# Two GpSimd subtractions of 1024 columns written as two of 512: attention and mixture-of-experts block on one core

## The chip, the cores and the metric

The kernel runs on one core of a Trainium2 chip. A core has a matrix engine (TensorE, PE in the profile), VectorE (DVE), ScalarE (ACT), GpSimd (POOL), SyncE (SP), which issues DMA transfers, and 16 DMA engines. The metric is the device time of one execution in microseconds, lower is better. The engines run their own instruction streams in order and meet only at semaphores.

## The reference

`x` is (4, 1024, 128) in float32. The block is:

```
x = x + layernorm(attention(layernorm(x)))      # own layernorm inside, 16 heads of 64, latents of 64, rotary embedding
x = x + layernorm(moe(layernorm(x)))            # 8 experts, hidden size 256, top 2 of each token
```

Attention projects the normalised rows to a 64-wide latent for queries and one for keys and values, from there to 16 heads, rotates queries and keys, and takes a plain softmax over all 1024 keys. The router takes a softmax over the experts' logits, picks two experts and weighs them with a second softmax. Everything is wanted to float32's accuracy, or near it.

## The kernel before

To keep accuracy with 16-bit matmuls, a float32 value is carried as two parts: a high part (its rounded or cut 16-bit form) and a low part (the value less its high part, in float16). Making low parts is work for VectorE and GpSimd, and two of the GpSimd helpers that make them are what the diff touches.

**Groups and steps.** Attention is 32 groups (4 batches by 8 pairs of heads, numbered from 0), each of 16 steps. In a step TensorE makes two tiles of scores, 128 keys by 512 queries each (L853, L855), ScalarE takes their exponents into the step's `probs` buffer of 128 by 1024 (L1129), and somebody makes `probs_lo`, the low part of the exponents, float32 less the top half of its bits. Three steps later TensorE multiplies both parts with the values (`values`, L874 to L878: the wait for the low part is at its start). There are four `probs` and `probs_lo` buffers, so low parts can be at most that far behind.

**Who makes the low parts.** VectorE makes them in steps 2, 4, 6, 8, 10 and 12 of a group (`low`, L1442), GpSimd in the other ten (`low`, L1852). In the last two groups VectorE has ten of the sixteen. Each engine does the step's work one step later. In all, 200 are on VectorE and 312 on GpSimd.

**What else GpSimd does in a group.** For the group after next: four rotary subtractions of 512 columns in steps 3, 5, 7 and 9 (`rope_add`, L1836), and two low parts of the rotated queries and keys, 1024 columns each, in steps 11 and 13 (`low_rotated`, L1846; in group 1 alone the data lies in two buffers, and two instructions of 512 do it, L1844). For the group before: two additions to the output sum in steps 10 and 14 (L1861). In groups 4, 8 and 16 it also centres and scales the next batch's rows (`normalise_batch`, L1881 and L1884, 512 columns each), and in groups 11, 19 and 27 the rows for the experts (`normalise_input`, L1891, L1894). From the end of group 29 it also issues the indirect DMAs that send each token's row to its experts' slots (`send`, L1899), 48 of them between its other work, and these must all have landed before the experts' phase can load its first unit.

**What VectorE does in a group.** 16 scans that take each query's maximum (L1421, the result frees one of three PSUM banks that TensorE's side work goes round), the rotary products (L1404, L1409), the difference of keys (L1413), its six low parts, the division by the softmax's sum (L1450, L1452) and the low part of the attention rows (L1434). In the groups after a batch it also does that batch's residual, statistics and routing: small instructions on a few columns (L1546 to L1622). The routing of the third batch ends in `place` (L1607 to L1625), which gives every token its slot and releases the sends.

**After attention** comes the experts' phase: units of 256 slots are loaded, multiplied and stored (L961, L984), tokens are fetched back and the last norm is taken. The last batch is routed inside that phase.

The order of instructions on each engine is written out by hand by step and group; no scheduler moves anything.

Of the kernel before, what the change touches and what calls it, by code (L numbers as in the profile page):

```python
# [9 lines left out]
BF16 = mybir.dt.bfloat16  # L10
U32 = mybir.dt.uint32
I32 = mybir.dt.int32
ALU = mybir.AluOpType
# [13 lines left out]
HALF = 512  # L27
CHUNKS = S // HALF
# [175 lines left out]
def program(nc, x, w_pairs, w_out, w_down, ln_scale, ln_bias, router, w_gate, w_up, w_dn,  # L204
            rope_cos, rope_sin, identity, expert_rows, expert_ids, out):
    with ExitStack() as ctx:
# [3 lines left out]
        def sem(name):  # L210
            return ctx.enter_context(nc.semaphore(name))
# [101 lines left out]
        with ExitStack() as phase:  # L313
            def sb1(name, shape, dt=F32):
                return sb(name, shape, dt, phase)
# [11 lines left out]
            rot = [sb1(f"rot{i}", [P, S]) for i in range(2)]  # L327
# [4 lines left out]
            qk_hi = [[sb1(f"qk_hi{p}{i}", [P, S], F16) for i in range(2)] for p in range(2)]  # L332
            qk_lo = [[sb1(f"qk_lo{p}{i}", [P, S], F16) for i in range(2)] for p in range(2)]
# [8 lines left out]
            probs_lo = [sb1(f"probs_lo{i}", [P, 2, HALF], F16) for i in range(4)]  # L342
# [52 lines left out]
        def rotated(n, a, t):  # L395

            return rot_second[a][t] if n == 1 else rot[a][:, t * HALF:(t + 1) * HALF]
# [49 lines left out]
        lo_dve, lo_pool = sem("lo_dve"), sem("lo_pool")  # L447
# [1383 lines left out]
        def _(pool):  # L1831
# [6 lines left out]
            def low_rotated(n, a):  # L1838
                par = n % 2
                pool.wait_ge(qk_hi_done, 4 * n + (4 - 2 * a))  # L1840
                if n == 1:
                    for t in range(CHUNKS):
                        cols = slice(t * HALF, (t + 1) * HALF)
                        last = pool.tensor_tensor(qk_lo[par][a][:, cols], rotated(n, a, t), qk_hi[par][a][:, cols], ALU.subtract)  # L1844
                else:
                    last = pool.tensor_tensor(qk_lo[par][a][:], rot[a][:], qk_hi[par][a][:], ALU.subtract)  # L1846
                last.then_inc(qk_lo_done, 1)

            def low(g, s):
                pool.wait_ge(probs_done, g * KEY_TILES + (2 * s + 2))  # L1850
                p = probs[s % 4][:].rearrange("p a n -> p (a n)")
                pool.tensor_tensor(probs_lo[s % 4][:].rearrange("p a n -> p (a n)"), p,  # L1852
                                   p.bitcast(BF16).rearrange("p (n two) -> p n two", two=2)[:, :, 1],
                                   ALU.subtract).then_inc(lo_pool, 1)

            def add_projected(m, c):
                b = batch_of(m)
# [202 lines left out]
```

## Time and profile before

| | us |
|---|---|
| median of 3 runs | 1638.31 (1634.99 to 1638.36) |
| the profiled execution | 1630.24 |
| its span, first to last instruction | 1628.5 |

| engine | busy us | share of the span |
|---|---|---|
| TensorE matmul | 1378.4 | 85% |
| GpSimd | 1278.0 | 78% |
| VectorE | 1179.2 | 72% |
| ScalarE | 1106.2 | 68% |

Matmuls are pipelined and their ends modelled, so TensorE's share says that it nearly always has something in hand, not that it is at its peak. The attention stage lasts from about 54.5 to 1349 us, 40 us a group on average; the fastest groups take 37 us, the slowest over 46. In most of that stretch all four engines are over 70% busy, and each feeds the next within a few microseconds, so what counts is who waits for whom at the end of a step, and how much time an instruction has to spare before it is waited for.

### The profile page before, as it was taken

To read this page: it belongs to the slowest core of one execution; us is meant where nothing else is said; L and a number is where in the kernel's file an instruction comes from. 1 tells how busy PE (TensorE), PEld (TensorE's weight loads), DVE (VectorE), ACT (ScalarE), POOL (GpSimd) and SP (SyncE) were. 2 spreads that over 40 slices of the span, in tenths; PEclk is the share of its full clock that TensorE was granted. 3 is DMA by queue.
4 is the path that set the end of the run, shared out by engine and by line. 5 is a ranking of instruction groups with operands and counts; after the bars stand their busy time and mean duration, and the time that the engine had idled before them with its cause. 6 is when DMAs were issued, how large, how long until landed. Compare 5 with 4: busy or idle time off the path is not lost. (4 is left out here: it accounts for less than half of the span.)

```text
span 1628.5 us, 45320 instructions
## 1 busy us (share of the span) xinstructions
PE 1378.4 (85%) x17750; PEld 893.2 (55%) x17750; DVE 1179.2 (72%) x2692; ACT 1106.2 (68%) x2136; POOL 1278.0 (78%) x777
## 2 busy tenths in 40 slices
PE   4899999999999999999999999999998867864150
PEld 1366666665556556656565566655655545753040
DVE  7788777778887887788878877778788775451046
ACT  2778777787778777777777677777776653652055
POOL 5588998889889889898898788988977885455703
PEclk7899999999999999999999999999999998997575
DMA  5333333432332232323322323223224213222222
GB/s 176 101 105 111 114 108 106 120 80 73 80 86 72 73 99 73 79 73 86 86 68 72 85 73 80 76 76 84 68 73 160 68 40 100 79 82 83 58 59 76
DMA packets 111233, 140.88 MB, mean 87 GB/s; under 512 B 17712, under 2 KB 59952, under 8 KB 110640
## 3 DMA queue, kind: packets, MB, share of 16 engines
q1 hardware_dynamic: 106928, 129.60, 28.7%
q0 software_dynamic: 4096, 8.40, 1.8%
q8 instruction: 144, 2.36, 0.6%
q14 instruction: 65, 0.53, 0.1%
HBM read 23.50 MB, written 19.92 MB: 27 GB/s over the span
## 5 line engine op out<-in xcount | busy, mean ns | idle before, releaser
L1129 ACT ACTIVATE probs<-psum 128x512 f32<-128x512 f32 x1024 | 613.7, 601 | 201.8 <-PE psum L855 189.7
L1852 POOL TENSOR_TENSOR probs_lo<-probs 128x1024 f16<-128x1024 f32 x312 | 641.6, 2066 | 131.0 <-ACT probs L1129 130.3
L1421 DVE CUSTOM_DVE_ANT_0 scan_out<-psum,ahead 128x512 f16<-128x512 f32 x512 | 348.3, 686 | 213.4 <-PE psum L753 192.8
L874 PE MATMUL psum<-cv,probs 128*128 128x66 f16 x4096 | 480.1, 193 | 25.0 <-POOL probs_lo L1852 24.4
L876 PE MATMUL psum<-cv,probs 128*128 128x64 f16 x4096 | 479.6, 194 | 0.0
L878 PE MATMUL psum<-cv,probs_lo 128*128 128x66 f16 x4096 | 478.5, 193 | 0.0
L876 PEld LDWEIGHTS psum<-cv,probs 128*128 128x128 bf16 x4096 | 382.6, 98 | 110.6 <-issue 3.8
L874 PEld LDWEIGHTS psum<-cv,probs 128*128 128x128 bf16 x4096 | 387.6, 98 | 86.3 <-POOL probs_lo L1852 19.5
L855 PE MATMUL psum<-q_max,k_ones 65*128 65x512 f16 x1024 | 392.7, 384 | 0.0
L853 PE MATMUL psum<-q_both,k_twice 128*128 128x512 f16 x1024 | 390.8, 382 | 0.7 <-issue 0.6
L878 PEld LDWEIGHTS psum<-cv,probs_lo 128*128 128x128 f16 x4096 | 382.2, 99 | 0.0
L1442 DVE TENSOR_TENSOR probs_lo<-probs 128x1024 f16<-128x1024 f32 x200 | 327.2, 1637 | 1.9 <-ACT probs L1129 1.1
L1113 ACT ACTIVATE ahead<-psum 128x512 f32<-128x512 f32 x512 | 304.5, 595 | 31.0 <-PE psum L753 30.6
L753 PE MATMUL psum<-k_diff,q_lone 128*128 128x512 f16 x512 | 197.8, 386 | 38.8 <-DVE max_all L1421 16.9
L753 PE MATMUL psum<-qk_hi,q_lone 128*128 128x512 f16 x512 | 196.5, 384 | 5.8 <-DVE max_all L1421 2.6
L1836 POOL TENSOR_TENSOR rot<-rot,t_swapped 128x512 f32<-128x512 f32 x122 | 160.3, 1314 | 41.5 <-DMA t_swapped<-t_sin 41.2
L1846 POOL TENSOR_TENSOR qk_lo<-rot,qk_hi 128x1024 f16<-128x1024 f32 x62 | 165.1, 2663 | 0.0
L855 PEld LDWEIGHTS psum<-q_max,k_ones 65*128 65x128 f16 x1024 | 99.8, 97 | 85.2 <-issue 2.5
L853 PEld LDWEIGHTS psum<-q_both,k_twice 128*128 128x128 f16 x1024 | 100.8, 98 | 81.9 <-issue 3.9
L753 PEld LDWEIGHTS psum<-k_diff,q_lone 128*128 128x128 f16 x512 | 50.8, 99 | 120.3 <-DVE max_all L1421 29.1
L1904 POOL DMA_INDIRECT y_got<-slots_out,slot_of x64 | 60.7, 949 | 60.6 <-DMA slots_out<-y_sb 41.2
L1706 DVE TENSOR_TENSOR fuse<-psum,act_sb 128x512 f32<-128x512 f32 x46 | 31.7, 689 | 105.4 <-remote 47.4
(214 smaller groups left out, 2013.5 us busy)
## 6 DMA issues: line engine op xcount, KB each, us to landing
t_swapped<-t_sin SPq DMA_DIRECT2D x248, 128.0 KB, 2.0
k_twice<-qk_hi SPq DMA_DIRECT2D x128, 128.0 KB
q_lone<-qk_hi SPq DMA_DIRECT2D x64, 128.0 KB, 2.3
q_both<-qk_hi SPq DMA_DIRECT2D x64, 128.0 KB
q_both<-qk_lo SPq DMA_DIRECT2D x64, 128.0 KB
q_max<-qk_hi SPq DMA_DIRECT2D x64, 128.0 KB
k_ones<-qk_lo SPq DMA_DIRECT2D x64, 128.0 KB
z_unit<-slots_in SPq DMA_DIRECT2D x46, 128.0 KB, 2.4
```

What stands on the lines that cost most here:

```text
L753: pe.matmul(dst, q_lone[n % 2][a][:, t * P:(t + 1) * P], keys, start=True, stop=True).then_inc(done, 1)
L853: pe.matmul(score_ps[at], k_twice[par][h][:, k0:k0 + P], q_both[par][h][:, qh * HALF:(qh + 1) * HALF], start=True, stop=False)
L855: mm = pe.matmul(score_ps[at], k_ones[h][:, k0:k0 + P], q_max[h][:, qh * HALF:(qh + 1) * HALF], start=False, stop=True)
L874: pe.matmul(acc, high[:, q * P:(q + 1) * P, 1], v[:, 0:VLO], start=opens, stop=False, skip_group_check=True)
L876: pe.matmul(acc[:, 0:DH], high[:, q * P:(q + 1) * P, 1], v[:, VLO:VW], start=False, stop=False, skip_group_check=True)
L878: mm = pe.matmul(acc, probs_lo[t % 4][:, i, q * P:(q + 1) * P], v[:, 0:VLO], start=False, stop=kp == 3 and i == 1, skip_group_check=True)
L1113: act.activation(ahead[m % 2][:], bank[BANK_OF["diff", n, m]], ACT.Relu).then_inc(ahead_done, 1)
L1129: act.activation(probs[s % 4][:, i, :], score_ps[tile % SCORE_BANKS], ACT.Exp, scale=SCALE).then_inc(probs_done, 1)
L1421: dve.tensor_tensor_reduce(scan_out[m % 2][:], bank[BANK_OF["base", n, m]], ahead[m % 2][:], 1.0, LOWEST, ALU.add, ALU.max, max_all[a][:, ...
L1442: dve.tensor_tensor(probs_lo[s % 4][:].rearrange("p a n -> p (a n)"), p, p.bitcast(BF16).rearrange("p (n two) -> p n two", two=2)[:, :, 1] ...
L1846: last = pool.tensor_tensor(qk_lo[par][a][:], rot[a][:], qk_hi[par][a][:], ALU.subtract)
L1852: pool.tensor_tensor(probs_lo[s % 4][:].rearrange("p a n -> p (a n)"), p, p.bitcast(BF16).rearrange("p (n two) -> p n two", two=2)[:, :, 1 ...
```

## The change

Both helpers write their 1024 columns in two instructions of 512. The semaphore that tells of the result is raised by the second, and the wait stands ahead of the first, as before. VectorE, ScalarE, TensorE and SyncE run the same instructions in the same order; the norms' instructions on whole tiles stand on GpSimd and ScalarE in both kernels.

```
             def low_rotated(n, a):
                 par = n % 2
                 pool.wait_ge(qk_hi_done, 4 * n + (4 - 2 * a))
-                if n == 1:
-                    for t in range(CHUNKS):
-                        cols = slice(t * HALF, (t + 1) * HALF)
-                        last = pool.tensor_tensor(qk_lo[par][a][:, cols], rotated(n, a, t), qk_hi[par][a][:, cols], ALU.subtract)
-                else:
-                    last = pool.tensor_tensor(qk_lo[par][a][:], rot[a][:], qk_hi[par][a][:], ALU.subtract)
+                for t in range(CHUNKS):
+                    cols = slice(t * HALF, (t + 1) * HALF)
+                    last = pool.tensor_tensor(qk_lo[par][a][:, cols], rotated(n, a, t), qk_hi[par][a][:, cols], ALU.subtract)
                 last.then_inc(qk_lo_done, 1)
 
             def low(g, s):
                 pool.wait_ge(probs_done, g * KEY_TILES + (2 * s + 2))
                 p = probs[s % 4][:].rearrange("p a n -> p (a n)")
-                pool.tensor_tensor(probs_lo[s % 4][:].rearrange("p a n -> p (a n)"), p,
-                                   p.bitcast(BF16).rearrange("p (n two) -> p n two", two=2)[:, :, 1],
-                                   ALU.subtract).then_inc(lo_pool, 1)
+                for cols in (slice(0, HALF), slice(HALF, 2 * HALF)):
+                    last = pool.tensor_tensor(probs_lo[s % 4][:].rearrange("p a n -> p (a n)")[:, cols], p[:, cols],
+                                              p.bitcast(BF16).rearrange("p (n two) -> p n two", two=2)[:, cols, 1],
+                                              ALU.subtract)
+                last.then_inc(lo_pool, 1)
```

GpSimd's order from step 10 of a group to the first steps of the next, before (`probs_lo` is `low`, `qk_lo` is `low_rotated`, `oacc` the output sum):

```order
L1852 TENSOR_TENSOR probs_lo<-probs 128x1024
L1861 TENSOR_TENSOR oacc<-oacc,o_part 128x512
L1846 TENSOR_TENSOR qk_lo<-rot,qk_hi 128x1024
L1852 TENSOR_TENSOR probs_lo<-probs 128x1024
L1846 TENSOR_TENSOR qk_lo<-rot,qk_hi 128x1024
L1852 TENSOR_TENSOR probs_lo<-probs 128x1024
L1861 TENSOR_TENSOR oacc<-oacc,o_part 128x512
L1852 TENSOR_TENSOR probs_lo<-probs 128x1024 x4
```

The same place on GpSimd in the changed kernel (lines have moved by one to three):

```order
L1850 TENSOR_TENSOR probs_lo<-probs 128x512 x2
L1860 TENSOR_TENSOR oacc<-oacc,o_part 128x512
L1843 TENSOR_TENSOR qk_lo<-rot,qk_hi 128x512 x2
L1850 TENSOR_TENSOR probs_lo<-probs 128x512 x2
L1843 TENSOR_TENSOR qk_lo<-rot,qk_hi 128x512 x2
L1850 TENSOR_TENSOR probs_lo<-probs 128x512 x2
L1860 TENSOR_TENSOR oacc<-oacc,o_part 128x512
L1850 TENSOR_TENSOR probs_lo<-probs 128x512 x8
```

Nothing has changed places; each 1024-column row is now two of 512, so up to the low part of step 14 six instructions more stand here.

GpSimd's order where the sends begin, at the end of group 29, before (`slots_in` rows are the indirect DMAs):

```order
L1846 TENSOR_TENSOR qk_lo<-rot,qk_hi 128x1024
L1852 TENSOR_TENSOR probs_lo<-probs 128x1024
L1899 DMA slots_in<-z_rows,slot_of 7936x256
L1846 TENSOR_TENSOR qk_lo<-rot,qk_hi 128x1024
L1899 DMA slots_in<-z_rows,slot_of 7936x256
L1852 TENSOR_TENSOR probs_lo<-probs 128x1024
L1861 TENSOR_TENSOR oacc<-oacc,o_part 128x512
L1899 DMA slots_in<-z_rows,slot_of 7936x256
```

The same place on GpSimd in the changed kernel:

```order
L1843 TENSOR_TENSOR qk_lo<-rot,qk_hi 128x512 x2
L1850 TENSOR_TENSOR probs_lo<-probs 128x512 x2
L1898 DMA slots_in<-z_rows,slot_of 7936x256
L1843 TENSOR_TENSOR qk_lo<-rot,qk_hi 128x512 x2
L1898 DMA slots_in<-z_rows,slot_of 7936x256
L1850 TENSOR_TENSOR probs_lo<-probs 128x512 x2
L1860 TENSOR_TENSOR oacc<-oacc,o_part 128x512
L1898 DMA slots_in<-z_rows,slot_of 7936x256
```

The sends keep their places among the steps; every low part between them is two instructions.

## Rows read from the trace of the kernel before

**Rows 1.** Windows, attention (length; PE, PEld, DVE, ACT, POOL busy; clock; DMA); page, L1442.
```profile
54.50:1349.00 1294.50, 1219.36 (x16226) 772.84 (x16226) 1033.70 (x2193) 968.93 (x1857) 1122.43 (x617) 0.99 0.31 85
...
L1442 DVE TENSOR_TENSOR probs_lo<-probs 128x1024 f16<-128x1024 f32 x200 | 327.2, 1637 | 1.9 <-ACT probs L1129 1.1 <-issue 0.5
```

**Rows 2.** Source lines L1852, L1846, L1844, L1442: duration in ns, least/median/most.
```profile
L1852 POOL TENSOR_TENSOR probs_lo<-probs x312: 1884/1897/2979, 58.8 to 1360.2; 128x1024 f16<-128x1024 f32 x156
...
L1846 POOL TENSOR_TENSOR qk_lo<-rot,qk_hi x62: 2121/3111/3196, 31.0 to 1256.4; 128x1024 f16<-128x1024 f32 x62
...
L1844 POOL TENSOR_TENSOR qk_lo<-o_part,qk_hi x2: 1152/1154/1155, 51.5 to 52.7; 128x512 f16<-128x512 f32 x2
...
L1442 DVE TENSOR_TENSOR probs_lo<-probs x200: 1174/1226/4340, 65.5 to 1348.7; 128x1024 f16<-128x1024 f32 x100
```

**Rows 3.** Timeline of GpSimd: start us, us, line; two 512-column instructions back to back.
```profile
51.54 2.27 POOL L1844 TENSOR_TENSOR qk_lo<-o_part,qk_hi 128x512 f16<-128x512 f32 x2 [2.36 <-ACT qk_hi L1107]
```

**Rows 4.** Timelines of VectorE, GpSimd, TensorE, end of group 12; windows, columns as in 1.
```profile
564.05 2.16 DVE L1565 TENSOR_TENSOR hots<-ids_sb,top_at 128x64 f32<-128x64 f32 x1
566.25 2.82 DVE L1442 TENSOR_TENSOR probs_lo<-probs 128x1024 f16<-128x1024 f32 x1
...
563.95 2.19 POOL L1846 TENSOR_TENSOR qk_lo<-rot,qk_hi 128x1024 f16<-128x1024 f32 x1
566.09 1.90 POOL L1852 TENSOR_TENSOR probs_lo<-probs 128x1024 f16<-128x1024 f32 x1
567.94 2.25 POOL L1861 TENSOR_TENSOR oacc<-oacc,o_part 128x512 f32<-128x512 f32 x1
...
569.74 0.39 PE L753 MATMUL psum<-k_diff,q_lone 128*128 128x512 f16 x1 [2.06 <-DVE max_all L1421]
...
570.00:574.00 4.00, 4.00 (x33) 2.24 (x32) 3.86 (x10) 1.99 (x4) 3.90 (x3) 0.57 0.29 70
```

**Rows 5.** Timelines of VectorE and TensorE, end of group 21.
```profile
931.65 2.31 DVE L1521 TENSOR_TENSOR z_rows<-res_sb,z_rows 128x512 f16<-128x512 f32 x1
...
937.45 0.39 PE L753 MATMUL psum<-k_diff,q_lone 128*128 128x512 f16 x1 [1.60 <-DVE max_all L1421]
```

**Rows 6.** Timelines of GpSimd, VectorE, TensorE, groups 28 and 29.
```profile
1200.36 1.89 POOL L1852 TENSOR_TENSOR probs_lo<-probs 128x1024 f16<-128x1024 f32 x1 [1.10 <-ACT probs L1129]
...
1200.66 2.67 DVE L1442 TENSOR_TENSOR probs_lo<-probs 128x1024 f16<-128x1024 f32 x1
...
1204.20 0.39 PE L753 MATMUL psum<-k_diff,q_lone 128*128 128x512 f16 x1 [2.73 <-DVE max_turned L1428]
...
1218.03 1.47 DVE L1571 TENSOR_TENSOR w_chosen<-egap,w_chosen 128x8 f32<-128x8 f32 x1
...
1222.19 0.27 PE L757 MATMUL psum<-ident,max_all 128*8 128x128 f32 x1 [0.91 <-DVE max_all L1421]
```

**Rows 7.** Timeline of VectorE, `place` ahead of the sends.
```profile
1247.55 2.06 DVE L1607 TENSOR_TENSOR over_step<-counts,steps_of 128x96 f32<-128x96 f32 x1
...
1249.93 1.46 DVE L1610 TENSOR_TENSOR_SCAN unit_ends<-units_of,zeros 128x8 f32<-128x8 f32 x1
```

**Rows 8.** Chain that ended last, in order of time: start us, us; end of the sends.
```profile
1350.88 1.90 POOL probs_lo L1852
...
1359.23 2.24 DMA slots_in<-z_rows,slot_of
```

**Rows 9.** Timelines of GpSimd and TensorE, from step 10 of group 23 on.
```profile
1002.28 2.04 POOL L1852 TENSOR_TENSOR probs_lo<-probs 128x1024 f16<-128x1024 f32 x1 [1.39 <-ACT probs L1129]
...
1016.69 7.44 POOL L1852 TENSOR_TENSOR probs_lo<-probs 128x1024 f16<-128x1024 f32 x4
...
1018.85 0.19 PE L874 MATMUL psum<-cv,probs 128*128 128x66 f16 x1
```

**Rows 10.** Timelines of GpSimd and VectorE, a rows' norm beside rotations, group 8.
```profile
377.89 1.28 POOL L1836 TENSOR_TENSOR rot<-rot,t_swapped 128x512 f32<-128x512 f32 x1
...
378.23 2.02 DVE L1442 TENSOR_TENSOR probs_lo<-probs 128x1024 f16<-128x1024 f32 x1
```

## The prediction

> **What bounds the kernel now.** I read the windows of the attention stage first, then GpSimd's source lines, then the timelines of VectorE and GpSimd side by side, and last the chain of waits. The reader is to see four things.
>
> First, no engine alone sets the pace of the 1294.5 us of attention. GpSimd is busy for 1122.4 of them [rows 1], so 172 us are free, but not evenly. Second, VectorE and GpSimd stop each other. VectorE's low part takes 1.17 to 1.23 us when left alone and up to 4.34 [rows 2]; with a mean of 1.637 over 200 it spends (1.637 - 1.226) x 200 = 82 us held up [rows 1, 2]. At the end of group 12 one sees how: a VectorE instruction with two operands in SBUF that comes 0.1 us after a GpSimd instruction has begun ends when that one ends (564.05 + 2.16 = 566.21, against 563.95 + 2.19 = 566.14), and the low part behind it comes at 566.25 into a GpSimd instruction of 1.90 us, waits to its end at 567.99 and runs 1.08 us [rows 4]. GpSimd's next instruction, issued at 567.94, waits meanwhile: it takes 2.25 us, where one of the same size that nobody stops takes 1.28 [rows 10]. So whoever runs is not interrupted, and the other takes over at the end of an instruction. Third, such a hold-up reaches TensorE where VectorE's scan is late in freeing a bank: 2.06 us idle at 569.74, and then a stretch at the lower clock level (1.2 GHz; 0.57 granted over 4 us) [rows 4]. Fourth, from 1254 to 1359 us the chain that ended last lies on GpSimd, low parts and sends in turn, and all that follows waits for the last send to land [rows 8].
>
> **The change part by part.** It adds 312 + 62 = 374 instructions to GpSimd [rows 2] and nothing elsewhere. Two of 512 columns back to back take 2.27 us [rows 3], one of 1024 at least 2.12 [rows 2]: 0.15 us for each split, 56 us of GpSimd in all. For the exponents' low part, which reads every second 16-bit word, no row shows 512 columns; its extra lies between 0 (if the second half's start is fully hidden) and 2 x 1.154 - 2.121 = 0.19 us (if nothing is), and I take the 0.15 of the nearest row. The Trainium skill, GPSIMD Engine Reference, section 2.1, puts the dispatch of an instruction at one indirect call, tens of cycles. As an estimate from that page that would be under 0.08 us at its 1.2 GHz, and the costs below would be half of what I count; the pair in rows 3 shows more, and the sum goes by the row.
>
> Most of the 56 us lies in GpSimd's free time. It doesn't in three places.
>
> (a) The sends. 14 low parts and one rotated low part lie on the chain between the first send and the last: 15 x 0.15 = 2.25 us, straight on the path to the end [rows 8].
>
> (b) The ends of fast groups. In group 23 GpSimd starts the low part of step 9 on time (it waited 1.39 us for it at 1002.28) and has no pause after that; the low part of step 14 is the first of the four at 1016.69, ends a quarter of 7.44 us later, at 1018.55, and TensorE takes it at 1018.85: 0.3 us to spare [rows 9]. Six split instructions lie between, 0.9 us. Eight groups (2, 3, 5, 7, 13, 15, 23, 24) end in this way, with 0.3 to 0.7 us to spare, 4.1 in all: 8 x 0.9 - 4.1 = 3.1 us of new waits of TensorE.
>
> (c) The groups in which GpSimd also norms rows (4, 8, 11, 16, 19, 27). There GpSimd has no pause, and VectorE's low part falls into a rotation each time and waits it out (378.23, 2.02 us, beside 377.89) [rows 10], so VectorE goes at GpSimd's pace. Four rounds of two steps with one split low part each: 6 x 4 x 0.15 = 3.6 us. The rotation isn't split, so nothing is won back there.
>
> Cost: 2.25 + 3.1 + 3.6 = 8.95 us.
>
> The gain is that VectorE need only wait for half an instruction where it comes into the first half. That is worth 0.97 us for the rotated low part and 0.86 for the exponents' (half of the time alone, less half the extra), and nothing where it comes in the second half, or into one that isn't split. It counts only where TensorE waited for VectorE:
>
> (d) Ends of groups 12 and 20 (the same routing step; one is shown). Both instructions of rows 4 come into first halves, 1.8 us less, and the idle 2.06 us before 569.74 all but goes. The clock's fall costs (1 - 0.57) x 4 = 1.7 us; I count half of it, since a smaller pause may do the same. 2 x (2.06 + 0.85) = 5.8 us.
>
> (e) Ends of groups 13 and 21: the low rows come into a first half (2.31 us), and the idle 1.60 us goes [rows 5]; the twin in group 13 is shorter, and I count 0.7. Together 2.3 us.
>
> (f) Groups 28 and 29: the low part at 1200.66 comes 0.30 us into one of 1.89 [rows 6], 0.85 us less of the 2.73 us idle; in group 29 the small instruction at 1218.03 is held up for most of its 1.47 us, and I count the pause of 0.91 us behind it as gone. Together 1.75 us.
>
> (g) `place`: L1607 and L1610 take 2.06 and 1.46 us [rows 7] where such small instructions alone take little (the one at 564.05 ends 0.07 us after GpSimd lets it in [rows 4]). Each comes into a split instruction's first half; the second then meets the second half of the one before, so I count 1.4 us of the 0.97 + 0.86, on the chain that leads to the sends.
>
> Gain: 5.8 + 2.3 + 1.75 + 1.4 = 11.25 us. Net 8.95 - 11.25 = -2.3. The profiled execution took 1630.24 us, 1.74 more than its span and 8.07 below the median of the runs shown, so it becomes 1627.9, and the median 1638.31 - 2.3 = 1636.0 us.
>
> **The rivals.**
>
> *The second half keeps its turn.* The two halves have no wait between them. If the second counts as begun when the first ends, VectorE waits for both, the gain is 0 and only the cost is left: 1638.31 + 8.95 = 1647.3 us. Against it: in rows 4 VectorE gets in at 567.99, although GpSimd's next was issued at 567.94. For it: there a semaphore wait stands between the two, and an instruction of VectorE that came a few hundredths of a microsecond after GpSimd's next had begun waited for all of that (564.05 shows one 0.1 us behind). The Trainium skill, SBUF — State Buffer, section "Who interferes with whom", says that whichever of the two issues first has the shared port pair for the whole instruction and that issue order decides who blocks. By that rule a second half that is queued ahead could hold VectorE out, which would give this rival's time; the rows agree on the whole instruction (566.14 and 567.99), and no row shows two halves.
>
> *A low part is cut in two by VectorE* (slower). Where VectorE gets in between halves, its 1.08 us falls inside a low part that TensorE waits for, not behind it. That decides where a low part has under 0.9 + 1.08 = 1.98 us to spare: in the eight groups of (b), and in five or so more with 1.1 to 1.9 us at the same step. Price: 8 x 1.98 - 4.1 = 11.7 us in place of 3.1, and 2.3 us for the five; cost 2.25 + 3.6 + 14.0 = 19.9, less the gain of 11.25, so 8.65 us slower, 1647.0. Against it: in rows 9 VectorE's low parts fall on steps 11 and 13, and the tight low part is that of step 14.
>
> *VectorE's relief reaches further.* I counted only pauses of TensorE that one can point at. Of the 82 us some 40% lie beside split instructions, and a third of these 33 us, 10 or so, could come off elsewhere, for VectorE and TensorE are within a few microseconds of each other in most groups. 1636.0 - 10 = 1626.0 us. Against it: in the fastest groups TensorE has no pause that this could fill.
>
> **How the numbers follow.** Forecast 0.42, further relief 0.25, the kept turn 0.18, the cut low part 0.15. A change of 0.2%, 3.3 us, is about what a measurement can tell. The forecast's own range is -7 to +2 us (cost 5 to 11, gain 9 to 13): of its 0.42, 0.19 is faster, 0.21 the same, 0.02 slower. Further relief is all faster. Of the kept turn 0.15 is slower and 0.03 the same (the extra may be nearer 0), of the cut low part 0.12 and 0.03. Faster 0.19 + 0.25 = 0.44, same 0.27, slower 0.29. The range for 8 in 10 runs from the further relief with a cost of little more than (a), 1638.3 - 14 = 1624, to the kept turn at 0.19 us a split (8.95 x 0.19 / 0.15 = 11.3), with a little more for TensorE's clock after new pauses, 1651.
>
> **What would show it.** GpSimd's busy time up by some 56 us, pairs of 512 columns at about 2.0 us for exponents and 2.27 for rotated rows; VectorE's low parts with a lower mean than 1.637 us and none near 4.3; the pauses before 569.74 and 937.45 and their twins gone and the clock whole there; the first send some 1.4 us earlier against the step before it, the last send about 2.25 us further behind the first. I'm wrong if VectorE, coming in a first half, ends with the second; if TensorE waits for GpSimd's low parts in groups where it didn't; or if GpSimd's pauses shrink by much more than 56 us.

## The result: 1.4% slower, and the profile after

The changed kernel takes 1659.72 us (median of 9 runs, 1652.94 to 1667.64) against 1635.66 us of the kernel before in the same session: a ratio of 1.0144, 95% interval 1.0118 to 1.0170, which is 24 us slower. The forecast was 1636.0 us, range 1624 to 1651. Both the value and the range missed.

The profiled execution of the changed kernel took 1674.77 us, 15 more than the median, so it shows more of the trouble than most executions have. The first lines of its page, and the attention stage [rows 1] (length; PE, PEld, DVE, ACT, POOL busy; clock; DMA):

```profile
span 1672.5 us, 45694 instructions
...
PE 1402.4 (84%) x17750; PEld 902.4 (54%) x17750; DVE 1184.3 (71%) x2692; ACT 1108.8 (66%) x2136; POOL 1344.2 (80%) x1151
```
```profile
56.20:1390.90 1334.70, 1236.98 (x16226) 777.85 (x16226) 1039.52 (x2195) 971.67 (x1858) 1188.74 (x988) 0.98 0.30 83
```

The stage is 40 us longer and GpSimd is busy for 66 us more in it. The source lines [rows 2], in nanoseconds, least/median/most:

```profile
L1850 POOL TENSOR_TENSOR probs_lo<-probs x624: 1030/1038/2079, 60.5 to 1401.8; 128x512 f16<-128x512 f32 x156
...
L1843 POOL TENSOR_TENSOR qk_lo<-rot,qk_hi x124: 1148/1159/2183, 31.7 to 1293.9; 128x512 f16<-128x512 f32 x124
...
L1442 DVE TENSOR_TENSOR probs_lo<-probs x200: 1172/1316/6173, 67.1 to 1389.3; 128x1024 f16<-128x1024 f32 x100
```

The halves cost what was forecast. But VectorE's low part, meant to wait less, now takes up to 6.17 us (4.34 before). Where that is, the timelines of GpSimd, VectorE and TensorE in group 3 show (start us, us, engine, line; in brackets the idle time and its releaser), and the window of 4 us behind (columns as for the stage):

```profile
176.47 5.03 POOL L1850 TENSOR_TENSOR probs_lo<-probs 128x512 f16<-128x512 f32 x5
181.47 1.26 POOL L1836 TENSOR_TENSOR rot<-rot,t_swapped 128x512 f32<-128x512 f32 x1
182.69 2.03 POOL L1850 TENSOR_TENSOR probs_lo<-probs 128x512 f16<-128x512 f32 x2
184.69 1.25 POOL L1836 TENSOR_TENSOR rot<-rot,t_swapped 128x512 f32<-128x512 f32 x1
...
180.85 6.17 DVE L1442 TENSOR_TENSOR probs_lo<-probs 128x1024 f16<-128x1024 f32 x1
...
188.24 0.61 PE L737 MATMUL psum<-c_both,w_hi 128*128 128x512 f16 x1 [4.57 <-DVE max_all L1421]
```
```profile
188.00:192.00 4.00, 3.76 (x20) 1.84 (x21) 3.21 (x7) 1.65 (x3) 0.00 (x0) 0.50 0.06 22
```

VectorE comes at 180.85, inside the last of five halves. That half ends at 181.50, then a rotation's sum, two halves and another sum go by, each at its undisturbed length, and VectorE runs only when GpSimd has nothing more to do, at 185.94: 185.94 + 1.08 = 187.02, where the 6.17 us end. I call this a hold: VectorE is passed over at an end at which GpSimd's next instruction starts at once (0.04 us ahead of the end; a back-to-back end below). The scans behind the low part come late, TensorE is idle for 4.57 us, and then it runs for a while at the lower clock level (0.50 granted over 4 us, 1.2 GHz). The same thing happens in groups 5, 9, 17 and 25. From the first exponent of a group to that of the next these five groups took 45.0, 45.0, 46.2, 45.2 and 46.9 us, against 38.1, 37.5, 41.1, 39.0 and 39.9 before: 33 us in all, of the 44 by which the two profiled spans differ.

What was forecast at the ends of groups also came: group 12 [rows 4], group 21 [rows 5].

```profile
589.58 1.21 DVE L1565 TENSOR_TENSOR hots<-ids_sb,top_at 128x64 f32<-128x64 f32 x1
590.82 2.08 DVE L1442 TENSOR_TENSOR probs_lo<-probs 128x1024 f16<-128x1024 f32 x1
...
593.57 0.39 PE L753 MATMUL psum<-k_diff,q_lone 128*128 128x512 f16 x1 [0.44 <-DVE max_all L1421]
...
963.93 1.52 DVE L1521 TENSOR_TENSOR z_rows<-res_sb,z_rows 128x512 f16<-128x512 f32 x1
```

The routing instruction takes 1.21 us instead of 2.16, TensorE's 2.06 us are 0.44, and the 1.60 us behind L1521 are gone (from there to the end of group 21 TensorE has no idle time over 0.15 us; early in group 22 it waits 0.65 us for a low part of GpSimd's).

### The profile page after: what moved, and what is told of

It reads as the page before. It is cut to its first block and busy times, and to the rows that moved or that the text cites. A ratio compares the mean times of both kernels' runs of the same rounds, so it can differ in the third digit from the quotient of the medians.

```text
span 1672.5 us, 45694 instructions
## 1 busy us (share of the span) xinstructions
PE 1402.4 (84%) x17750; PEld 902.4 (54%) x17750; DVE 1184.3 (71%) x2692; ACT 1108.8 (66%) x2136; POOL 1344.2 (80%) x1151
## 5 line engine op out<-in xcount | busy, mean ns | idle before, releaser
L1850 POOL TENSOR_TENSOR probs_lo<-probs 128x512 f16<-128x512 f32 x624 | 705.9, 1156 | 116.0 <-ACT probs L1129 115.2
L874 PE MATMUL psum<-cv,probs 128*128 128x66 f16 x4096 | 482.8, 194 | 31.0 <-POOL probs_lo L1850 30.5
L1442 DVE TENSOR_TENSOR probs_lo<-probs 128x1024 f16<-128x1024 f32 x200 | 332.9, 1665 | 2.4 <-ACT probs L1129 2.0
L1836 POOL TENSOR_TENSOR rot<-rot,t_swapped 128x512 f32<-128x512 f32 x122 | 170.9, 1401 | 33.5 <-DMA t_swapped<-t_sin 33.4
L1843 POOL TENSOR_TENSOR qk_lo<-rot,qk_hi 128x512 f16<-128x512 f32 x124 | 173.6, 1420 | 0.0
L1404 DVE TENSOR_TENSOR rot<-psum,cos_sb 128x512 f32<-128x512 f32 x124 | 85.7, 691 | 13.6 <-PE psum L737 5.8
```

The source lines that it names most:

```text
L874: pe.matmul(acc, high[:, q * P:(q + 1) * P, 1], v[:, 0:VLO], start=opens, stop=False, skip_group_check=True)
L1442: dve.tensor_tensor(probs_lo[s % 4][:].rearrange("p a n -> p (a n)"), p, p.bitcast(BF16).rearrange("p (n two) -> p n two", two=2)[:, :, 1] ...
L1850: last = pool.tensor_tensor(probs_lo[s % 4][:].rearrange("p a n -> p (a n)")[:, cols], p[:, cols], p.bitcast(BF16).rearrange("p (n two) -> ...
```

## The experiments

Two theories were set against each other. *Lost turn*: the 24 us are the holds, in which GpSimd goes on from one instruction to the next without a pause and VectorE isn't let in between. *GpSimd's time*: they are the price of 56 us more work on GpSimd. Times of all runs stand against the kernel before on the same chip in the same session; "longest low part" is the longest VectorE low part between 60 and 1225 us of the profiled execution, ahead of the sends.

| kernel | us | ratio, 95% interval | longest low part, us |
|---|---|---|---|
| before | 1635.66 | | 3.16 |
| changed kernel | 1659.72 | 1.0144 (1.0118 to 1.0170) | 6.17 |
| exponents only in halves | 1647.17 | 1.0054 (1.0032 to 1.0077) | 8.17 |
| rotated rows only in halves | 1635.29 | 0.9991 (0.9973 to 1.0009) | 2.73 |
| halves, wait between | 1659.61 | 1.0132 (1.0101 to 1.0163) | 2.29 |
| halves, wait behind | 1660.48 | 1.0138 (1.0105 to 1.0172) | 2.33 |
| wholes, wait behind | 1643.20 | 1.0040 (1.0017 to 1.0063) | 3.16 |
| 960 + 64 columns | 1676.09 | 1.0235 (1.0178 to 1.0292) | 8.16 |
| halves, short sums | 1621.08 | 0.9897 (0.9874 to 0.9920) | 7.21 |
| wholes, short sums | 1615.10 | 0.9863 (0.9838 to 0.9888) | 3.18 |
| halves, one pause a group | 1639.66 | 1.0016 (1.0003 to 1.0029) | 2.29 |
| 960 + 64, one pause a group | 1646.21 | 1.0064 (1.0043 to 1.0086) | 3.05 |
| wholes, one pause a group | 1639.77 | 1.0015 (1.0002 to 1.0028) | 3.15 |
| halves, pause at step 15 | 1639.37 | 1.0034 (1.0018 to 1.0051) | 2.29 |
| exponents halved in five groups | 1631.24 | 0.9971 (0.9952 to 0.9989) | 3.16 |
| the same in five others | 1638.39 | 1.0029 (1.0012 to 1.0047) | 3.16 |
| wholes, sums in four | 1636.30 | 0.9993 (0.9972 to 1.0015) | 3.16 |
| both kinds halved in five groups | 1627.05 | 0.9941 (0.9921 to 0.9961) | 2.68 |

**Each half of the change alone.** The other helper is as in the kernel before.

> Only the exponents' low parts in halves (312 of the 374 splits); the rotated rows' low parts whole, as before. Theory of the lost turn (in an unbroken run of GpSimd's instructions VectorE doesn't get its turn at the end of one, and a low part of VectorE's at step 3 is held 4.7 to 6.2 us; each such hold costs its group 5 to 7.5 us): the holds lie among exponents' halves and rotations, so they stay. At least three VectorE low parts of 4.5 us or more, and 1652 to 1662 us. Theory of GpSimd's time (each split makes GpSimd 0.15 us later, 56 us in all, and the 24 us lost are that in part): 312/374 of the loss stays, 1655.7 us. What tells them apart here is only where the time lies: in single groups of 5 to 7 us more, or spread over all.

> Only the rotated rows' low parts in halves (62 splits); the exponents' low parts whole, as before. Lost turn: no VectorE low part is held beyond one whole GpSimd instruction, none over 4.5 us, and the time is that of before, 1633 to 1638 us (the gains at the ends of groups 12, 20 and 28, which came from halved exponents, stay out). GpSimd's time: 62/374 of 24 us, 4 us, is lost: 1639.6 us.

Exponents alone: +9 us, one hold of 8.17 us in the profiled execution (group 16). Rotated rows alone: no change, no hold. Together they cost 24 us, three times the sum of the two (9 - 1.5), so the loss isn't a price for each split; that speaks against GpSimd's time, which expected 1655.7 and 1639.6. The lost turn missed too with the exponents alone: it expected at least three holds and 1652 us or more.

**A pause at every pair.** GpSimd waits for its own instruction, in the middle of each pair or behind it (the low parts of rotated rows likewise):

```
                 for cols in (slice(0, HALF), slice(HALF, 2 * HALF)):
                     last = pool.tensor_tensor(...)
+                    if not cols.start:                      # wait between
+                        last.then_inc(lo_half, 1)
+                        halves[0] += 1
+                        pool.wait_ge(lo_half, halves[0])
                 last.then_inc(lo_pool, 1)
+                pairs_made["lo"] += 1                       # wait behind, the other kernel
+                pool.wait_ge(lo_pool, pairs_made["lo"])
```

> As the changed kernel, but GpSimd waits for the first half of each pair before it starts the second (a semaphore of its own), so there is a pause in the middle of each pair. Lost turn: VectorE gets in at each such pause; no VectorE low part over 3.4 us, TensorE's gaps of 3.1 to 4.6 us in groups 3, 5, 9, 17 and 25 are gone, and the time is 1632 to 1645 us although GpSimd is busy or paused for longer than in the changed kernel. GpSimd's time: each pause adds to the 0.15 us of the split; with about 0.08 us each (a guess) 30 us more of GpSimd's time, so the loss grows from 24 to about 37 us: 1672 us.

> As the changed kernel, but GpSimd waits for the second half of each pair before it goes on to its next instruction; the two halves still follow each other unwaited. Lost turn: at most one pair stands between VectorE and a pause, so no VectorE low part over about 3.4 us (2.2 us of a pair and 1.18 us of its own); the long holds go, and with them most of the loss: 1636 to 1648 us. What is left against the kernel with the pause in the middle is what a missed turn inside a pair costs. GpSimd's time: about 1672 us, as with the pause in the middle.

The holds were gone, as the lost turn had it (2.29 and 2.33 us), and groups 3, 5, 9, 17 and 25 took 39.9, 39.0, 41.4, 40.4 and 41.5 us with the wait between. The times did not move, against the lost turn's forecast. Each pause is dear: where one instruction starts 0.04 us ahead of the end of the one before, a wait makes it start 0.08 us behind it, 0.12 us for each of 374, 44 us more on GpSimd by that estimate, and TensorE's wait for GpSimd's low parts of exponents is 38.6 and 37.5 us in these two, against 30.5 in the changed kernel and 24.4 before. These two could not say which part is which, so the next runs took the parts singly.

**Pauses, and as many instructions, without halves.** Whole low parts with a wait behind each; and pieces of 960 and 64 columns in place of 512 and 512.

```
-                for cols in (slice(0, HALF), slice(HALF, 2 * HALF)):
+                for cols in (slice(0, 960), slice(960, 2 * HALF)):
```

> The kernel before (every low part whole), but GpSimd waits for each low part before its next instruction, 374 times. In the kernel with a wait behind each pair such a wait turned an overlap of 0.04 us into a pause of 0.08 us, 0.12 us each, so some 44 us of GpSimd's time are added and nothing is halved. Theory of GpSimd's time (the two kernels with pauses were 23 and 24 us slower with 56 + 44 us more of it, 0.23 us for each): 10 us slower than before, 1646 us. Theory that only the halves hurt (lost turns, or VectorE's reads between the halves): the pauses give VectorE its turn for certain, and the time is that of before or a little less, 1630 to 1638 us.

> Each low part as 960 and 64 columns instead of 512 and 512: as many instructions as in the changed kernel and the same 0.15 us more for each pair, but VectorE that comes in the first piece waits almost as long as before. GpSimd's time: 0.23 us for each of 56 us, 13 us slower, 1649 us. Lost turn as a matter of back-to-back instructions: holds of VectorE's low parts as in the changed kernel, each longer than 4.5 us, and 1655 to 1670 us. Lost turn as a matter of short instructions: none over 4.5 us, since a 64-column piece lies beside a long one. If the 24 us came from halving itself and neither of these, 1636 us.

44 us of pauses cost 6.5 us with whole low parts, and TensorE's wait for them is 23.6 us: the pauses make low parts late only where these are in halves as well. The uneven pieces have the changed kernel's extra work and cost 38 us, more than either theory expected, with five holds of over 4.5 us in the profiled execution. GpSimd, VectorE and TensorE in the worst, group 8 of the uneven pieces:

```profile
376.39 6.04 POOL L1854 TENSOR_TENSOR probs_lo<-probs 128x960 f16<-128x960 f32 x6
382.38 1.28 POOL L1836 TENSOR_TENSOR rot<-rot,t_swapped 128x512 f32<-128x512 f32 x1
383.60 1.05 POOL L1884 TENSOR_TENSOR x_next_sb<-x_next_sb,moments_x 128x512 f32<-128x512 f32 x1
384.61 2.05 POOL L1854 TENSOR_TENSOR probs_lo<-probs 128x960 f16<-128x960 f32 x2
386.60 1.27 POOL L1836 TENSOR_TENSOR rot<-rot,t_swapped 128x512 f32<-128x512 f32 x1
387.82 1.05 POOL L1887 TENSOR_TENSOR x_next_sb<-x_next_sb,rstd_y 128x512 f32<-128x512 f32 x1
...
381.79 8.16 DVE L1442 TENSOR_TENSOR probs_lo<-probs 128x1024 f16<-128x1024 f32 x1
...
391.16 0.61 PE L737 MATMUL psum<-c_both,w_hi 128*128 128x512 f16 x1 [6.55 <-DVE max_all L1421]
```

VectorE waits through the ends of seven instructions and gets in when GpSimd runs dry at 388.87. So short pieces as such aren't needed; a long piece with a short one behind does the same.

**Less work on GpSimd.** The 122 rotation sums over 288 of their 512 columns (the rest of the sum is left out), with halves and with wholes.

> The changed kernel with GpSimd's 122 rope sums over 288 of their 512 columns (the rest of the sum is left out). One then takes about 0.80 instead of 1.27 us, worked out from the halves' 1.04 and the wholes' 1.89 us, so GpSimd gets back about 57 us, what the splits cost it. GpSimd's time: the loss goes, and the predicted gains at the ends of groups are left: 1630 to 1637 us. Lost turn: the order of the instructions is the same, so VectorE's low parts are still held for 4 to 6 us, and two thirds of the loss stay: 1648 to 1656 us.

> The kernel before with the same shorter rope sums, as the yardstick for the run with halves: GpSimd has 57 us less to do, and its low parts are whole. GpSimd's time with a slope that holds in both directions (0.23): 13 us faster, 1623 us. If GpSimd has slack enough in most groups of the kernel before: 1 to 5 us faster, 1631 to 1635 us. Lost turn says nothing of it.

Both are far faster than expected: 58 us less on GpSimd (0.80 instead of 1.27 us a sum where nobody stops it) gave 22 us with wholes and 17 with halves. With the work of the kernel before, halves still lose 6 us against wholes, and the profiled execution has two holds (7.21 and 5.21 us), fewer than the five of the changed kernel: GpSimd has more pauses with the shorter sums (147 ahead of the sends, against 121), which may be why.

**One pause a group**, ahead of the sum at step 3, where the holds began; with halves, uneven pieces and wholes:

```
+                    if s == 3:
+                        pool.wait_ge(lo_pool, lows_made[0])
                     if g < LAST - 1:
                         if s in ROPE_STEPS:
                             rope_add(g + 2, ROPE_STEPS.index(s))
```

> The changed kernel with one pause a group: ahead of the rotation's sum at step 3 GpSimd waits for its own last low part (32 pauses of some 0.12 us, 4 us in all). All long holds seen so far but one began at an end of a low part ahead of this sum. Lost turn: no VectorE low part over 4.5 us before the sends, the long groups are gone, and what is left is the price of 56 us of GpSimd's time (0.13 us for each by the kernel that paused behind whole low parts: 7 us) less the gains at the ends of groups (some 5 us): 1636 to 1643 us. GpSimd's time alone (0.23 us for each and 4 us more of it): 1659 to 1661 us, no change.

> The low parts as 960 and 64 columns, with the same one pause a group ahead of the rotation's sum at step 3. It has the changed kernel's GpSimd time and no earlier turn for VectorE. Lost turn: the holds that began at that place go (five of six), 1643 to 1655 us, against 1676 us without the pauses; the difference to the halves with the pause is what the earlier turn is worth. GpSimd's time alone: no change from 1676 us.

> The kernel before with the same one pause a group: the yardstick for the other two. It had no long hold before the sends, so both theories expect no change: 1634 to 1639 us. If it is faster by more than 3 us, the pause does something else than to end a hold, and the other two have to be read against it.

This settles where most of the 24 us are. 32 pauses bring the halves from +24 to +2.6 us and the uneven pieces from +38 to +10.5, though GpSimd has more to do in both. The pause alone costs the kernel before 2.5 us (just more than the nothing that was expected). VectorE's low parts in the kernel with halves and one pause, 60 to 1225 us:

```profile
L1443 DVE TENSOR_TENSOR probs_lo<-probs x174: 1173/1456/2293, 63.9 to 1214.6; 128x1024 f16<-128x1024 f32 x174
```

None waits longer than to the end of the one instruction that it came into. Between halves and uneven pieces, alike in number and nearly in work, lie 6.6 us by the medians. That is an estimate of what VectorE's earlier turn is worth, no more: the uneven pieces still had four lost turns, each of 0.3 us, the length of a piece of 64 columns.

**The length of the run, or the place?** The same single pause, three low parts earlier:

```
+                    if s == 15:
+                        pool.wait_ge(lo_pool, lows_made[0])
                     for c in range(CHUNKS):
                         if g and s == ADD_STEPS[c]:
```

> The changed kernel with one pause a group behind the low part that is made at step 15, three low parts (six halves) ahead of the place where the holds began. The boundary at which VectorE was refused stays back to back; only the run before it gets shorter, about 6 us instead of 23 to 65 us at VectorE's arrival. Over the traces so far every hold began in a run that had gone without a pause for more than 20 us, none of some 900 back-to-back boundaries in shorter runs. If the length of the run decides: no hold over 4.5 us before the sends, 1636 to 1643 us, as with the pause at the place itself. If the place decides (a short second half with a rotation's sum behind it): the holds stay, 1652 to 1665 us.

1639.37 us, no hold. GpSimd, VectorE and TensorE at the place in group 3 where the changed kernel has the hold of 6.17 us:

```profile
175.19 6.03 POOL L1851 TENSOR_TENSOR probs_lo<-probs 128x512 f16<-128x512 f32 x6
181.18 2.26 POOL L1837 TENSOR_TENSOR rot<-rot,t_swapped 128x512 f32<-128x512 f32 x1
...
180.46 1.84 DVE L1443 TENSOR_TENSOR probs_lo<-probs 128x1024 f16<-128x1024 f32 x1
...
183.52 0.39 PE L738 MATMUL psum<-c_both,w_hi 128*128 128x512 f16 x1 [0.24 <-DVE max_all L1422]
```

The same instructions stand behind each other (175.19 + 6.03 = 181.22, the sum starts at 181.18), but only 5 us after a pause instead of 23. VectorE comes 0.76 us ahead of the end of the last half and is served first: its low part ends at 182.30, and it is the sum that waits, 2.26 us instead of 1.27. So here the length of the unbroken run decides, not the place.

**Instructions without a pause, but whole low parts.** Is a long run enough? Each rotation sum of the kernel before as four of 128 columns:

> The kernel before with every low part whole, but each of GpSimd's 122 rotation sums as four instructions of 128 columns: 366 more instructions in the unbroken runs, nearly as many as the changed kernel's 374, and some 55 us more of GpSimd's time (0.15 us each). In all traces so far a hold began with at least 17 instructions behind it since GpSimd's last pause. If the number of instructions without a pause decides, whatever they are: VectorE's low parts are held for over 4.5 us in some groups, at other places than in the changed kernel, and 1650 to 1680 us. If the halved low parts themselves are needed (whole low parts had 49 back-to-back boundaries after 17 instructions or more, and no hold): no hold, and GpSimd's time alone costs 7 to 13 us, 1643 to 1649 us.

No hold, and no cost either. The source lines of the sums and, for 60 to 1225 us, of VectorE's low parts:

```profile
L1838 POOL TENSOR_TENSOR rot<-rot,t_swapped x488: 445/457/1511, 26.1 to 1245.4; 128x128 f32<-128x128 f32 x163
...
L1442 DVE TENSOR_TENSOR probs_lo<-probs x174: 1173/1454/3160, 67.1 to 1215.1; 128x1024 f16<-128x1024 f32 x174
```

This kernel's GpSimd runs are the longest of all (up to 110 us without a pause), VectorE's low parts met over 70 back-to-back ends after 17 instructions or more, as many as the shortest run with a hold had, and were let in at every one, and GpSimd's 366 further instructions cost nothing that can be measured. Shorter waits for VectorE don't hide a price here: the mean of its 200 low parts is 1.67 us, against 1.64 before. So neither the number of instructions nor GpSimd's time makes the loss. Ahead of the sends, and in these runs, it takes both: low parts in two pieces, and a run of over 20 us without a pause.

**Where the gain is.** Whole low parts, but halves (and the pause at step 3) in the groups to which the forecast gave its gains; then the same in five others; then in the first five with the rotated rows' low parts in halves too:

```
+                halved = g in (12, 13, 20, 21, 28)          # or (6, 7, 14, 15, 22)
+                for cols in (slice(0, HALF), slice(HALF, 2 * HALF)) if halved else (slice(0, 2 * HALF),):
...
-                if n == 1:                                  # low_rotated, the third kernel
+                if n == 1 or n - 2 in (12, 13, 20, 21, 28):
```

> Whole low parts, but the exponents' in halves in groups 12, 13, 20, 21 and 28 alone, where the forecast's gains lie, with one pause ahead of the rotation's sum at step 3 in these groups. Some 50 splits, 7.5 us of GpSimd's time. If the gains are real (groups 12, 13, 20 and 21 took 166.4 us in the profile of before, 159.1 in that of the changed kernel, 162.7 in that with only the rotated rows halved): 3 to 7 us less than before, 1629 to 1633 us. If they are the scatter from one execution to the next: 1635 to 1638 us.

> As the kernel with halves in five groups, but in groups 6, 7, 14, 15 and 22, where the forecast had costs and no gains, with the same pause in these. If the 6 us of that kernel came from its groups: no gain here, 1636 to 1641 us. If any fifty splits give it (a shift in the order of the groups, or chance): 1629 to 1633 us again.

> The kernel with the exponents' halves in groups 12, 13, 20, 21 and 28 and one pause in each, and in these five groups the rotated rows' low parts in halves too, ten splits more (1.5 us of GpSimd's time). If the forecast's gain at the ends of groups 12 and 20 rests on both instructions that VectorE met there, the first of them a rotated row's low part: 1 to 4 us less than with exponents alone, 1627 to 1631 us. If that gain doesn't come from these instructions: 1631 to 1634 us.

-4.7, +4.7 and -9.7 us by the ratios. The last is the fastest kernel with the whole computation: 1627.05 us, faster than both. Its VectorE at the end of group 12 [rows 4] and the window of rows 4:

```profile
567.00 1.20 DVE L1566 TENSOR_TENSOR hots<-ids_sb,top_at 128x64 f32<-128x64 f32 x1
568.23 2.08 DVE L1443 TENSOR_TENSOR probs_lo<-probs 128x1024 f16<-128x1024 f32 x1
```
```profile
570.00:574.00 4.00, 4.00 (x60) 2.41 (x58) 3.90 (x12) 2.97 (x7) 4.00 (x4) 1.00 0.26 60
```

TensorE works all the time there and at full clock (1.00 granted, where rows 4 have 0.57). Groups 12, 13, 20, 21 and 28 took 197.6 us in this execution against 207.7 before, and 205.9 with exponents alone in halves. The five others, halved, took 193.9 us against 193.1, so where that kernel's 4.7 us lie stays open.

## Why the prediction was wrong, step by step

**The step that failed is the premise "whoever runs is not interrupted, and the other takes over at the end of an instruction".** Rows 4 show it, and mostly it is true. I counted, in the 18 profiled executions and ahead of the sends, every VectorE low part that came into a GpSimd instruction at least 0.1 us before its end. Where GpSimd's last pause lay less than 20 us back, VectorE got in at all of about 1090 back-to-back ends. Where it lay further back it got in at all of over 200 in the kernels with whole low parts or halves in five groups, and was refused at 18 of 152 in the others: 14 holds of 4.2 to 8.2 us, and the four lost turns of 0.3 us. At over 500 ends with a pause behind them it was never refused.

The trace of the kernel before had a row against the premise, among the sends: the 4.34 us of rows 2, which the prediction quotes as the longest low part without asking where it lies (start us, us, VectorE and GpSimd).

```profile
1293.62 4.34 DVE L1442 TENSOR_TENSOR probs_lo<-probs 128x1024 f16<-128x1024 f32 x1
...
1292.76 0.96 POOL L1899 DMA_INDIRECT slots_in<-z_rows,slot_of  x1 [0.30 <-issue]
1293.74 1.90 POOL L1852 TENSOR_TENSOR probs_lo<-probs 128x1024 f16<-128x1024 f32 x1
1295.60 1.27 POOL L1861 TENSOR_TENSOR oacc<-oacc,o_part 128x512 f32<-128x512 f32 x1
```

VectorE comes 0.1 us before the end of a DMA's issue, waits out the low part behind it, is passed over at that one's end too, and gets in when the addition is done: 1295.60 + 1.27 + 1.08 = 1297.95, where the 4.34 us end.

All sums of the forecast rested on rows in which the other engine did take over, and none asked what happens in the stretches where GpSimd never pauses, which the text itself had pointed out for the norm groups. The missing term, the holds, is 1.0144 - 1.0016 = 1.28%, 21 us, by the pause at step 3, and 1.10%, 18 us, by the pause at step 15. At 33 us for five holds (6.6 each) that would be about three an execution; the profiled one had five, and the others are known by their times alone. Of its own signs of being wrong, two came: VectorE ended with a second half, and TensorE waited for GpSimd's low parts in groups where it hadn't.

**The rivals.** "The second half keeps its turn" had the right kind of cause, a queued GpSimd instruction that keeps VectorE out, and the wrong size: it took VectorE to wait for the second half alone, with no gain left, and came to 1647.3 us. Ahead of the sends VectorE mostly did get in between halves, and where it was refused, it waited for one to seven instructions more. The Trainium skill, SBUF — State Buffer, section "Who interferes with whom", by whose rule this rival was built, has issue order decide who blocks. Taken by the starts that the trace shows, VectorE was first at every end counted (at least 0.1 us ahead of it, GpSimd's next instruction 0.04 us), so the ends at which it got in agree with that and the 18 do not; taken by what may stand queued, it is the other way round. Among the sends the rival is right for five low parts of the profiled execution: in four, VectorE came during a DMA's issue and waited for both halves behind it (start us, us, VectorE and GpSimd of the changed kernel), in one it came early in the first half.

```profile
1323.62 3.60 DVE L1442 TENSOR_TENSOR probs_lo<-probs 128x1024 f16<-128x1024 f32 x1
...
1323.10 0.96 POOL L1898 DMA_INDIRECT slots_in<-z_rows,slot_of  x1 [0.30 <-issue]
1324.09 2.04 POOL L1850 TENSOR_TENSOR probs_lo<-probs 128x512 f16<-128x512 f32 x2
1326.29 1.79 POOL L1898 DMA_INDIRECT slots_in<-z_rows,slot_of  x1 [0.16 <-issue]
```

The low part that was cut in two by VectorE and the further relief were not what moved the time.

**The costs.** 0.15 us a split came: five halves in 5.03 us are 1.00 each, start to start, so a pair takes 2.00 where a whole takes 1.86 (1.90 less the overlap of 0.04). (a) The sends: from the first send's start to the last one's 109.1 us in the changed kernel and 108.0 to 112.0 in the others with halved or uneven exponents there, 104.7 us before and 105.3 to 107.0 in the others with whole ones; about 4 us between the means of the two kinds, 2.25 forecast. (b) TensorE waited for GpSimd's low parts 30.5 us instead of 24.4, and 2.6 us of the new waits stand where (b) put them, 1 to 5 us into the group behind: behind groups 2, 3, 13, 15, 23 and 24 (0.43 us at the low part of rows 9), none behind 5 and 7; 3.1 was forecast. Others came unforeseen: 0.3 us in group 0, 1.1 behind group 21, and 1.07 each at the ends of groups 8 and 16. (c) Its six groups took 258.5 us in all against 255.9 before, 2.6 of the 3.6 forecast, these two waits among them. TensorE's whole wait, as the page of the changed kernel has it:

```profile
L874 PE MATMUL psum<-cv,probs 128*128 128x66 f16 x4096 | 482.8, 194 | 31.0 <-POOL probs_lo L1850 30.5
```

**The gains.** (d) to (f) are real: halves in just these groups won 9.7 us (6.4 to 12.9), after the cost of their own 60 or so splits; (d) and (e) and group 28 were 9 of the 11.25 us forecast. (d) rests on the rotated row's low part most of all: of the 2.06 us of TensorE's pause at the end of group 12, 1.29 were left with only the exponents in halves, 0.34 with only the rotated rows. All in all the exponents alone won 4.7 us (1.8 to 7.9) in these groups. In (f) the 2.73 us became 1.89, 0.84 less, as forecast. (g) was wrong. The two instructions of rows 7 did get shorter, 2.06 to 1.22 and 1.46 to 0.73, but the two behind them, which took 0.17 us each, now meet a half of GpSimd's each (VectorE, changed kernel):

```profile
1283.85 1.22 DVE L1607 TENSOR_TENSOR over_step<-counts,steps_of 128x96 f32<-128x96 f32 x1
1285.11 0.25 DVE L1609 TENSOR_REDUCE units_of<-over_step 128x8 f32<-128x96 f32 x1
1285.39 0.73 DVE L1610 TENSOR_TENSOR_SCAN unit_ends<-units_of,zeros 128x8 f32<-128x8 f32 x1
1286.16 0.96 DVE L1611 TENSOR_TENSOR slot_base<-unit_ends,units_of 128x8 f32<-128x8 f32 x1
1287.15 0.97 DVE L1612 TENSOR_SCALAR slot_base<-slot_base 128x8 f32<-128x8 f32 x1
```

The four add up to 3.88 us, and to 3.86 before (2.06 + 1.46 + 0.17 + 0.17). The first send starts 6.96 us after L1607, and 6.94 before. While GpSimd still has pieces to do, this chain of small VectorE instructions gets one turn between any two of them; more pieces are more waits.

Without the holds the sum of the forecast would have been near: -2.3 us forecast, +2.6 measured with one pause a group, of which the pause itself costs 2.5 where low parts are whole. In part that is luck: (a) came out larger than forecast, and (g) at nothing. Two of the prediction's sums don't come out, without weight for this: costs of 5 to 11 and gains of 9 to 13 us span from -8, not -7, to +2; and the low end of the range for 8 in 10 runs, 14 us below the median, takes a cost of some 7 us, not "little more than (a)".

**What stays open** is why a run has to be long and why pieces of a low part have to be in it, and why among the sends a turn is lost within 2 us of a pause and with whole low parts too. The next instruction starts 0.04 us before the one before it ends (176.47 + 5.03 against 181.47), so by the profile two GpSimd instructions are under way at once at a back-to-back end, and a wait takes that away. The Trainium skill, GPSIMD Engine Reference, section 2.1 "Instruction dispatch", says that consecutive GpSimd instructions aren't a barrier for its eight cores: each core starts on the next one when its own share is done. The overlap of 0.04 us and the cure by a wait agree with that; cores that drift apart over a long run could leave no moment for VectorE, but no row here shows a single core, and the kernel with the sums in four runs for 110 us without a pause and without a hold. That this is the cause is argued, not shown.

## What to carry to other kernels

Where two engines take turns at one resource, an instruction that is cut in two is not only a shorter wait: look for the stretches in which the cutting engine never pauses, since there the turn itself can be lost, and one wait of the engine for its own instruction, at 0.12 us, brings it back. Cut only where a row shows that somebody waits for the whole and that the critical engine waits for him: 60 splits in five groups won 9.7 us, 374 everywhere lost 24. And before a wait is counted as gone, look at the instructions behind it, which may meet the second piece.

## What the runs showed of the hardware

VectorE and GpSimd meet not only at semaphores, as the opening has it, but also where a VectorE instruction, like the low part, reads two operands in SBUF: that one was passed over at the ends of up to seven GpSimd instructions in a row (8.16 us). Ahead of the sends that happened only with low parts in two pieces and after more than 20 us without a pause of GpSimd, at 18 of 152 ends, and a pause 5 us earlier was enough against it; among the sends it happened with whole low parts too, behind a DMA's issue (4.34 us in the kernel before). A semaphore wait of GpSimd on its own last instruction turns an overlap of 0.04 us into a gap of 0.08. And time on GpSimd has no single price in this kernel: 58 us less in its rotation sums gave 22 us, 44 us of pauses cost 6.5, and 366 more instructions in the sums, some 53 us when undisturbed (4 x 0.457 less 1.275 less 3 overlaps of 0.04, times 122), cost nothing that could be measured.
